# Edge sweeps written out tile by tile, zero writes moved under the sum over x, and fp32 products in two sweeps of a graph network kernel

## What was changed

Every sweep is written out (200 tiles, no hardware loop, no register offsets) by `slot_sweep`, in which stages run at fixed lags of tiles behind each other; all indices are converted once at its start. The zeros are written in `sum_x`, from the same time as its gathers; its scatters run 52 tiles behind, from a ring of 60 kept sums, and wait for the zeros. In hop1 the term of the tile's own row is a TensorE product with a diagonal matrix `keep`, and the carry goes into row 0 of the gathered rows; in hop2 the half row is a product with the diagonal matrix `half` and no longer a VectorE operation. In hop2 and gcn2 (`whole`) the turned rows are kept as one fp32 copy and each product is one fp32 matmul, not `mm3`. Root, inverse and shift of the norm are taken for four tiles at a time. The core of the diff:

```diff
-            v.memset(zeros[:, :], 0.0).then_inc(blank, 1)        # setup, ZERO_COLS = 2048
-                sp.dma_start(flat[lo:lo + n, :], zeros[0:n, :]).then_inc(zeroed, 16)
+def sum_x(nc, g):                                               # ZERO_COLS = 512
+        @block.sync
+        def _(sp):
+            sp.wait_ge(blank, 1)
+            for lo in range(0, zero_rows, P):
+                sp.dma_start(flat[lo:lo + n, :], zeros[0:n, :]).then_inc(zeroed, 16)
+            def gather(t):
+                wait(pool, summed, t.k - T8 + 1)
+                pool.indirect_dma_start(rows[:, t.b8, 0:D], None, g.x, ...)
+            def scatter(t):
+                if t.k == 0:
+                    wait(pool, zeroed, 16 * zero_n)
+                wait(pool, kept_ready, t.k + 1)
+                wait(pool, scattered[t.b8], t.k // T8 * 16)
+                pool.indirect_dma_start(g.agg_table, ..., kept[:, t.k % SUMS_KEPT, :], ...)
+            slot_sweep(ET, [(0, gather), (SCATTER_LAG, scatter)])
...
+def edge_sweep(nc, g, phase, table, index, coef, states, self_coef, weights=(), whole=False, ...):
+            def total(t):
+                out = sums_ps[t.k % 3][:, 0:D]
+                wait(pe, emptied, t.k - 2)
+                if halves:
+                    pe.matmul(out, half[:, :], state[1][:, t.b16, :], start=True, stop=False, ...)
+                if not products:
+                    pe.matmul(out, keep[:, t.m, :], state[0][:, t.b16, :], start=True, stop=False, ...)
+                wait(pe, same_ready, t.k + 1)
+                wait(pe, carried, t.k)
+                pe.matmul(out, same[:, t.m, :], rows[:, t.b8, :], start=products and not halves, stop=True, ...)
...
+                    if whole:
+                        ins = pe.matmul(out, high[:, t.m, c, :], w[:, c % KC, :], start=False, ...)
+                    else:
+                        ins = mm3(pe, out, (high[:, t.m, c, :], low[:, t.m, c, :]), ...)
...
+            slot_sweep(ET, [(3, total)] + ([(8, layer), (5, turn)] if products else []))
...
+            stages = [(6, keep_turned), (3, carry)] if products else [(3, carry), (4, take_sums)]
+            stages += [(17, normalize), (12, root)] if norm else ([(9, finish)] if products else [])
...
-        edge_layer(nc, g, "hop1", g.x2_table[0:N + EP + T8, :], ROW_Z, C_APPNP, [x2], D_KEEP, result=h1)
-        edge_layer(nc, g, "hop2", g.x2_table, ROW_H, C_APPNP, [h1, x2], D_HALF2, [g.wl2], True, 0,
-                   result=x3, norm=True)
-        edge_layer(nc, g, "gcn1", g.x3_table, ROW, C_GCN, [x3], DIS2, [g.wg0, g.wres], False, 1, result=y1)
-        edge_layer(nc, g, "gcn2", g.y1_table, ROW, C_GCN, [y1, x3], DIS2, [g.wg1, g.wres], False, 2,
-                   norm=True)
+        edge_sweep(nc, g, "hop1", g.x2_table[0:N + EP, :], ROW, C_APPNP, [x2], D_KEEP, result=h1)
+        edge_sweep(nc, g, "hop2", g.x2_table, ROW_H, C_APPNP, [h1, x2], D_HALF2, [g.wf_l2], True, True, 0, x3, True)
+        edge_sweep(nc, g, "gcn1", g.x3_table, ROW, C_GCN, [x3], DIS2, [g.wg0, g.wres], False, False, 1, y1)
+        edge_sweep(nc, g, "gcn2", g.y1_table, ROW, C_GCN, [y1, x3], DIS2, [g.wf1, g.wf_res], True, False, 2, None, True)
```

More of the change, by code:

```diff
@@ L46 @@
 BIG = 1e30
-ZERO_COLS = 2048
+ZERO_COLS = 512
 SKIP = float(1 << 23)
-(KEY, SRC, DSTG, SCAT, ROW, ROW_H, C_APPNP, C_GCN, D_HALF, D_KEEP, D_HALF2, DIS2, EW, LAST, ROW_Z) = range(15)
+(KEY, SRC, DSTG, SCAT, ROW, ROW_H, C_APPNP, C_GCN, D_HALF, D_KEEP, D_HALF2, DIS2, EW, LAST) = range(14)
 NFIELD = 16
@@ L213, in _ @@
                 sp.dma_start(out, src, allow_slow_non_contiguous=True).then_inc(load_e, 16)
[L214 to L217, removed]
-                sp.dma_start(flat[lo:lo + n, :], zeros[0:n, :]).then_inc(zeroed, 16)
-            sp.dma_start(g.x2_table[N + g.EP:N + g.EP + T8, :], zeros[0:T8, 0:D]).then_inc(zeroed, 16)
             sp.wait_ge(iotas, 3)
-            sp.wait_ge(blank, 8)
+            sp.wait_ge(blank, 7)
             sp.dma_start(g.node_table.rearrange("(p r) c -> p (r c)", p=g.NTP),
@@ L346, in _ @@
                     link(v.tensor_copy(st_l2t[:, k, n * P:(n + 1) * P], ps[:, 2 * k + n, 0:P]))
-            for w, src in ((g.w1, st_w1), (g.w2, st_w2), (g.wl2, st_l2t), (g.wg0, st_g0), (g.wg1, st_g1),
+            for w, src in ((g.w1, st_w1), (g.w2, st_w2), (g.wl2, st_l2t), (g.wg0, st_g0),
                            (g.wres, st_res), (g.ws0, st_s0), (g.ws1, st_s1)):
@@ L353, in _ @@
                 link(v.tensor_copy(g.wgat[:, :, D + s * H:D + (s + 1) * H], st_at[:, :, s * P:s * P + H]))
+            for w, src in ((g.wf_l2, st_l2t), (g.wf1, st_g1), (g.wf_res, st_res)):
+                link(v.tensor_copy(w[:, :, :], src))
             link(v.tensor_copy(bias_high[:, :, :], brow[:, :, 0, :]))
@@ L379, in _ @@
                                  ).then_inc(w_turned, 1)
[L385 to L405, removed]
@@ L408 @@
[L408 to L427, removed]
@@ L430, in tile_loop @@
[L430 to L448, removed]
@@ L451 @@
[L451 to L544, removed]
-            v.wait_ge(self.gathered[t.b - t.m + b], t.d17)
-        v.tensor_scalar(self.next_index[:, t.b - t.m:t.b + 1],
-                        self.g.edge_fields[:, bass.ds(t.at(1) + (T8 - MS + 1), MS), self.index], 1.0, None, ALU.mult
-                        ).then_inc(self.index_ready, 1)
-    def pe_sum(self, pe, t, emptied):
-        pe.wait_ge(self.same_ready[t.m], t.now)
-        pe.wait_ge(emptied[t.m], t.back(MS).now)
-        if self.split:
-            first = isinstance(t.s, int) and t.s == 0 and t.b == 0
-            self.wait_rows(pe, t)
-            ins = pe.matmul(self.ps[t.m][:, 0:D], self.same[:, t.m, :], self.rows[:, t.b, :], start=True, stop=first,
-                            skip_group_check=True)
-            if not first:
-                last = t.back(1)
-                pe.wait_ge(self.carried[last.m], last.now)
-                ins = pe.matmul(self.ps[t.m][:, 0:D], self.same[0:1, t.m, :], self.carry[0:1, last.m, :], start=False,
-                                stop=True, skip_group_check=True)
-            ins.then_inc(self.summed_in_psum[t.m], 1)
-            return
-        if isinstance(t.s, int) and t.s == 0 and t.b == 0:
-            self.wait_rows(pe, t)
-        else:
-            pe.wait_ge(self.carried[t.back(1).m], t.back(1).now)
-        pe.matmul(self.ps[t.m][:, 0:self.width], self.same[:, t.m, :], self.rows[:, t.b, :], start=True, stop=True,
-                  skip_group_check=True).then_inc(self.summed_in_psum[t.m], 1)
@@ new lines, with _, gather, scatter @@
+SCATTER_LAG = 52
+SUMS_KEPT = 60
+def sum_x(nc, g):
+    ET, N = g.ET, g.N
+    W = D + 2
+    with ExitStack() as ctx:
+        m = Memory(nc, ctx, "sum")
+        row_index = m.sb("row_index", [P, ET], I32)
+        to_index = m.sb("to_index", [P, ET], I32)
+        zeros = m.sb("zeros", [P, ZERO_COLS])
+        rows = m.sb("rows", [P, T8, W])
+        same = m.sb("same", [P, MS, P])
+        kept = m.sb("kept", [P, SUMS_KEPT, D])
+        sums_ps = [m.ps(f"sums{k}", [P, 512]) for k in range(MS)]
+        blank = m.sem("blank")
+        zeroed = m.sem("zeroed")
+        index_ready = m.sem("index_ready")
+        gathered = m.sems("gathered", T8)
+        scattered = m.sems("scattered", T8)
+        counts_ready = m.sem("counts_ready")
+        same_ready = m.sem("same_ready")
+        summed = m.sem("summed")
+        carried = m.sem("carried")
+        kept_ready = m.sem("kept_ready")
+        deg_ready = m.sem("deg_ready")
+        zero_rows = N * D // ZERO_COLS
+        zero_n = -(-zero_rows // P)
+        block = ctx.enter_context(nc.Block())
+        @block.sync
+        def _(sp):
+            sp.wait_ge(blank, 1)
+            flat = g.agg_table.rearrange("(a r) d -> a (r d)", r=ZERO_COLS // D)
+            for lo in range(0, zero_rows, P):
+                n = min(P, zero_rows - lo)
+                sp.dma_start(flat[lo:lo + n, :], zeros[0:n, :]).then_inc(zeroed, 16)
+            sp.wait_ge(zeroed, 16 * zero_n)
+        @block.gpsimd
+        def _(pool):
+            limit = pool.alloc_register("sum_limit")
+            pool.reg_mov(limit, N - 1)
+            pool.wait_ge(index_ready, 2)
+            def gather(t):
+                wait(pool, summed, t.k - T8 + 1)
+                pool.indirect_dma_start(rows[:, t.b8, 0:D], None, g.x,
+                                        bass.IndirectOffsetOnAxis(row_index[:, t.k:t.k + 1], 0)
+                                        ).then_inc(gathered[t.b8], 16)
+            def scatter(t):
+                if t.k == 0:
+                    wait(pool, zeroed, 16 * zero_n)
+                wait(pool, kept_ready, t.k + 1)
+                wait(pool, scattered[t.b8], t.k // T8 * 16)
+                pool.indirect_dma_start(g.agg_table, bass.IndirectOffsetOnAxis(to_index[:, t.k:t.k + 1], 0),
+                                        kept[:, t.k % SUMS_KEPT, :], None, bounds_check=limit, oob_is_err=False
```

(61 more changed lines are left out.)

501 lines of the change are left out of this document (236 added, 265 removed).

## The program it belongs to

```python
# layer 0 (GIN):   the "sum over x" is neigh
neigh = segment_sum(x[src], dst, N)
h = relu(((1 + eps) * x + neigh) @ W1 + b1) @ W2 + b2      # then batch norm
# layer 1 (GAT):   8 heads, softmax over the edges of each destination
# layer 2 (APPNP): "hop1" and "hop2", self loops in norm
for _ in range(2):
    h = 0.5 * segment_sum(norm[:, None] * h[src], dst, N) + 0.5 * x
out = relu(h) @ W.T + b
# layer 3 (GCN):   "gcn1" and "gcn2"
for l in range(2):
    agg = segment_sum(norm[:, None] * (x @ W[l])[src], dst, N) + b[l]
    x = relu(agg + x @ resW + resb)
```

## Baseline

| | us |
|---|---|
| time, median of 3 runs (6348.89 to 6355.39) | 6352.75 |
| the profiled execution's own time | 6360.23 |
| its span | 6358.5 |

### Its profile

How to read it: one execution, slowest core, us unless ns; L and a number is a source line. 1 busy time by engine, 2 the same in 40 slices (tenths; PEclk the granted TensorE clock), 3 DMA queues, 4 the chain that set the end, 5 groups by cost and what they waited for, 6 DMA issues and landing times. The chain is left out here.

```text
span 6358.5 us, 115251 instructions
## 1 busy us (share of the span) xinstructions
PE 5153.7 (81%) x29774; PEld 4125.0 (65%) x29774; DVE 4214.2 (66%) x12333; ACT 3353.2 (53%) x6762; POOL 3201.2 (50%) x3294
## 2 busy tenths in 40 slices
PE   0444599999994999999997888799965569998887
PEld 0111488888873888888887777644344458887776
DVE  2333355555544999999995877733388875558887
ACT  0111255555553888888884766611155545555555
POOL 0677544566663555555555766344333323336665
PEclk9999999999996999999999999855599999999999
DMA  8322343444433666666663444355555544544554
GB/s 347 104 87 92 97 136 133 130 133 136 130 117 135 254 253 254 253 254 254 253 254 130 130 123 125 98 174 171 167 174 179 177 153 158 158 148 143 158 162 134
DMA packets 407839, 1060.05 MB, mean 167 GB/s; under 512 B 87521, under 2 KB 91571, under 8 KB 401316
## 3 DMA queue, kind: packets, MB, share of 16 engines
q1 hardware_dynamic: 295514, 835.13, 37.1%
q0 software_dynamic: 105600, 220.64, 12.6%
q10 hardware_dynamic: 6580, 2.64, 0.2%
HBM read 557.64 MB, written 517.16 MB: 169 GB/s over the span
## 5 line engine op out<-in xcount | busy, mean ns | idle before, releaser
L1965 POOL TENSOR_SCALAR dense_rows<-dense_raw,dense_mom,dense_dev 128x256 f32<-128x256 f32 x391 | 473.3, 1224 | 645.5 <-DVE dense_shift L1898 645.5
L495 POOL DMA_INDIRECT hop_rows<-x_table,hop_next_index x400 | 380.9, 952 | 731.4 <-DVE hop_next_index L546 540.0
L570 PE MATMUL sum_sums_psum<-sum_rows,sum_same 128*128 128x258 f32 x400 | 239.8, 703 | 414.0 <-ACT sum_rows L511 274.9
L102 PE MATMUL gin_y_psum<-gin_hid_high,half_w 128*128 128x512 f32 x1568 | 522.6, 403 | 0.8 <-DVE gin_hid_low L1439 0.7
L102 PE MATMUL gin_hid_psum<-gin_x_high,half_w 128*128 128x512 f32 x1568 | 499.2, 390 | 2.4 <-DVE gin_x_low L1444 2.4
L570 PEld LDWEIGHTS sum_sums_psum<-sum_rows,sum_same 128*128 128x128 f32 x400 | 100.2, 311 | 553.3 <-issue 553.3
L1439 DVE TENSOR_TENSOR gin_hid_low<-gin_hid,gin_hid_high 128x512 fp32r<-128x512 f32 x392 | 261.5, 688 | 266.4 <-ACT gin_hid_high L1470 266.1
L1876 DVE BATCH_NORM_STATS2 dense_stats<-dense_raw 128x6 f32<-128x256 f32 (+1 forms) x1173 | 412.4, 414 | 10.1
L779 DVE TENSOR_TENSOR gcn_turned_low<-gcn_turned_psum,gcn_turned_high 128x512 fp32r<-128x512 f32 x400 | 275.1, 688 | 215.6 <-ACT gcn_turned_high L691 215.6
L1464 ACT ACTIVATE gin_hid<-gin_hid_psum,all_b_col 128x512 f32<-128x512 f32 x392 | 269.7, 688 | 238.4 <-DVE gin_hid_low L1439 171.9
L495 POOL DMA_INDIRECT gcn_rows<-x_table,gcn_next_index x200 | 189.7, 948 | 328.3 <-DVE gcn_next_index L546 246.3
(11 more groups left out here) (286 smaller groups left out, 17848.0 us busy)
## 6 DMA issues: line engine op xcount, KB each, us to landing
x_table<-dense_rows SPq DMA_DIRECT2D x291, 512.0 KB, 2.7
hop_state<-x_table SPq DMA_DIRECT2D x300, 256.0 KB
x_table<-hop_res SPq DMA_DIRECT2D x200, 256.0 KB, 2.7
gcn_state<-x_table SPq DMA_DIRECT2D x200, 256.0 KB
gin_x<-in_x_dram SPq DMA_DIRECT2D x97, 512.0 KB
gin_agg<-agg_table SPq DMA_DIRECT2D x97, 512.0 KB
y_table<-gin_y SPq DMA_DIRECT2D x97, 512.0 KB
dense_y<-y_table SPq DMA_DIRECT2D x97, 512.0 KB
```

The costliest lines, as they stand in the source:

```text
L102: m = pe.matmul(out, lhs[a], rhs[b], start=first and n == 0, stop=last and n == 2, skip_group_check=True)
L495: pool.indirect_dma_start(self.rows[:, t.b, 0:D], None, self.table, bass.IndirectOffsetOnAxis(self.next_index[:, t.b:t.b + 1], 0)).then_in ...
L570: pe.matmul(self.ps[t.m][:, 0:self.width], self.same[:, t.m, :], self.rows[:, t.b, :], start=True, stop=True, skip_group_check=True).then_ ...
L1965: ins = pool.tensor_scalar(rows2[0:t.parts, t.par, r, :], raw[0][0:t.parts, r, :], mom[0:t.parts, 0, r, 0:1], dev12[0:t.parts, 1, 1, r:r + 1],
```

## Timing with the edit

The edit saved 8.0% of the run time.

The kernel after takes 5847.47 us (5838.33 to 5857.59, 8 runs) against 6354.07 us for the kernel before on the same chips: a ratio of 0.9196, 95% interval 0.9182 to 0.9211, so 507 us less. The forecast was 6,035 us with a range down to 5,930.

A forecast was written before the change was run, and what follows sets the result against it. It took GpSimd to pace the sum over x, TensorE the first hop and first GCN sweep, VectorE the second hop. 6,353 - 100 - 170 - 60 - 10 + 45 gave about 6,058, lowered to 6,035 us; range 5,930 to 6,180.

The forecast's parts named there:

- the first hop's clock: First hop: if products over 128 partitions bring the full clock, 1.45 us a tile, 290 us for 460, 170 saved.
- TensorE's price of a tile in the second hop and the last GCN sweep: TensorE at 2.65 us a tile in the second hop, 60 saved; about 3.35 in the last GCN sweep, 45 lost.
- What was there before: TensorE's time before: 1.73 us a tile in the second hop, 85% of 3.12 us in the last GCN sweep.
- A product more: Second hop: TensorE gains one product a tile, priced at 0.57 us.
- The exchange of three fp32r products for one fp32 product: Second hop and last GCN sweep: 0.57 us against three records of 0.13, 0.18 more for each exchange.
- The fp32 products: Last GCN sweep: TensorE pays four times 0.18 us, about 3.35 a tile, 45 us lost.
- The zeros: Sum over x: gathers start without waiting for the zeros; 115 us off the setup, 15 given back, 100 saved.
- The first GCN sweep: First GCN sweep: TensorE-bound, keeps its products, 10 us saved.
- The other side: First hop at half clock saves nothing, fp32 chunks cost 0.3 us more, zeros hold scatters 100 us: about 6,390; slower 0.05.

## Afterwards

### Why the prediction was right in direction and wrong in size

The forecast was 6,035 us (5,930 to 6,180), a gain of about 318 us; measured were 5847.47 us, a gain of 507.

**The largest part of the measured gain: the first hop's clock.** In the kernel before the first hop ran at a granted clock of 0.50 (1.2 GHz) with TensorE 100% busy, because every second product took its operands from one partition. With only that product widened to 128 partitions in the kernel before (the other 127 rows zeros), the clock was 1.00 (2.4 GHz) and the kernel took 6157.51 us against 6354.14: 197 of the 507 us by one product. The change has the same effect, since both its products in this hop take 128 partitions: about 203 us there. The forecast named this mechanism and gave it 170 us; it expected 1.45 us a tile, and the kernel after issues a gather each 1.25 us, at 0.98 of the DMA. That the clock would rise was right, though the forecast only said "if": no row of the kernel before shows it.

The Trainium skill, "TensorE: Matmul & The Clock Gate", Part 1, lists 2.4 GHz for a busy TensorE and 1.2 GHz for an idle one; by that rule the row with 100.00 us busy in 100 us at 0.50 would not be expected. The measurement decides: busy by its records was not enough, the number of partitions of one product changed it.

**The step that failed: TensorE's price of a tile in the second hop and the last GCN sweep.** The forecast took TensorE's busy time of the kernel before (1.73 and 2.65 us a tile), added 0.57 us for the new product in the second hop and 0.18 us for each whole fp32 product in place of three fp32r ones, and got 2.65 and 3.35 us a tile: 60 us gained and 45 lost. Measured were 176 and 66 us gained, 227 us away from the forecast, more than the whole miss; the rest nearly cancels (33 us more gained in the first hop, 8 in the first GCN sweep, 11 in the part not changed, 57 less in the sum over x). That VectorE held the second hop before, and that TensorE would hold both sweeps after, was right. All three terms of TensorE's sum were too large:

- What was there before. The first GCN sweep makes the same products a tile as the last one did before, and with TensorE full it takes 2.38 us (797 records in 100 us, 19 a tile), not 2.65. With three fp32r products put back into the kernel after, the second hop takes 1.90 us (684 records, 13 a tile), of which 0.43 are the new product: 1.47, not 1.73. In a dense stream the records of matmuls overlap (797 in 100 us, none of whose groups has a mean under 0.27 us); where TensorE waits in between they count in full. The Trainium skill, "Perfetto Trace Analysis", says so in its opening note: busy time of matmuls is a bad metric because they are pipelined. This case's trace agrees.
- A product more: 0.43 us, not 0.57. The 0.57 us were half of what a product took in the first hop at half the clock, 1.15 us from start to start. In a stream it would have been 0.86 there (an estimate, twice 0.43); in that hop each product began with its weight load. The Trainium skill, "FP8 and Floating Point Precision", TensorE Precision Notes, counts four passes for true fp32. An estimate from that page and 2.4 GHz is 256 columns times four, 0.43 us a product; the timeline of the second hop after has two such products starting 0.43 us apart, so the trace agrees:

```profile
4600.71 0.60 PE L537 MATMUL hop_sums_psum<-hop_state,hop_half 128*128 128x256 f32 x2
4601.14 0.59 PE L547 MATMUL hop_sums_psum<-hop_rows,hop_same 128*128 128x256 f32 x2
```

- The exchange of three fp32r products for one fp32 product: 0.081 us, not 0.18. With the first GCN sweep's 800 products exchanged too, that sweep took 559.0 us in place of 494.4, with TensorE at 100% in both.

With the measured terms the same sum closes: 1.47 + 0.43 + 2 times 0.08 is 2.06 us in the second hop, and 2.38 + 4 times 0.08 is 2.70 us in the last sweep; the stretches of the kernel after give 2.06 (534 records, 11 a tile) and 2.71 (554, 15 a tile).

**How the second hop came down by 176 us.** In the kernel before VectorE held it, at 2.94 us a tile, with no wait for another engine that the trace shows. From 582.7 us (first to last product of a turned row) the runs lead to 406.8 in steps: loops written out alone, 24 us; the half row moved to TensorE alone, 40. With these, with VectorE's copies of fields and indices gone and at the old lags and order of all engines, it took 487.9; that is 31 us more, which no run took alone. Long lags and norm scalars by fours together brought 87 us: about 43 for the scalars, and about 43 because VectorE's inverse no longer waits for ScalarE's root. VectorE's new order brought 24, and the whole fp32 products cost 30. Two of these depend on each other. Norm scalars by fours brought nothing in the new order of VectorE's operations (377.0 against 376.9), and the second hop of the kernel before has no wait for the root, since the half row stands between moments and inverse there: the wait comes when VectorE's order gets shorter at the old lags. With the half row moved alone it shows in half of the tiles, and so that run gained 40 us and not the 66 that 0.33 us a tile would be. In the last sweep the same step, long lags and scalars by fours, brought 60 us. There the wait was in the kernel before too: in 63% of the tiles the inverse starts within 0.06 us of the root's end.

**The fp32 products are not a gain.** The last sweep gained in spite of them: with three fp32r products put back in both sweeps the kernel took 5786.84 us, 61 less. The forecast had their sign right. It made a loss of the last sweep because it put TensorE at 3.35 us a tile, above the 3.12 of the whole tile before; at 2.71 it lies below.

**The zeros.** Forecast were 100 us, 115 off the setup and 15 given back; measured are 43. The first gather came after 48.6 us of waiting and not 177, which is 128 off. But the zeros still had to be written before the first scatter: 51 MB with gathers beside them, at 381 GB/s for both, until about 206 us, and GpSimd waited 69.4 us for that. After this the stage has GpSimd's old pace, one DMA each 1.28 us, 400 of them through one engine, and other idle time of GpSimd grew by some 20 us. In all 85 us were given back and not 15. No run took the zeros alone; this is read from the two traces.

**The first GCN sweep.** 10 us forecast, 18 measured; TensorE-bound before and after, as said. 6 of it came with the loops written out alone.

**The other side.** The forecast's strongest way to a slower kernel, a first hop that stays at half the clock, would have needed the clock to follow something else than the partitions; widening one product settled that. Its sum of 6,390 us does not come out of its terms either: without the first hop's gain, with six chunks a tile 0.12 us dearer and with 100 of the 115 us of the zeros given back, they make about 6,457.

### What to carry to other kernels

Look at the granted clock of each stage beside its busy share: a stage at 100% busy and half the clock may be cured by widening one product over all partitions, which made no record longer here. Price TensorE's tile from a stage in which its products stream, by records in 100 us over records a tile, and not from its busy time in a stage where it waits: TensorE's prices made 227 us of error here. Where another engine is at 85 to 90%, ask what ended its idle time. If it is its own operation ahead, the engine is the limit, and the distances from start to start say what an operation costs; if it is another engine, follow the ring before reordering, since a new order of VectorE's operations at the old lags made this kernel 223 us slower. An operation that waits for another engine's answer (here the inverse, for the root) wants a lag of whole tiles once little stands between question and answer.

### What the runs showed of the hardware that was not expected

- In the first hop TensorE's granted clock depended on the partitions of one product's operands. With products of 128 and of 1 partition in turn, records without a gap, it stayed at 0.50 through the whole first hop; with 128 and 128 it was 0.67 in the first 10 us of gathers and 1.00 in the next. The product from one partition was not shorter: 710 ns a record, against 715 for the one from 128 at the same clock.
- In the sum over x the rows say a clock of 1.00, yet a record of 258 columns takes 703 ns before and after, where one of 264 columns takes 433 in the GAT layer and one of 256 takes 378 to 403 ns in later sweeps at 1.00 and 715 at 0.50:

```profile
L570 PE MATMUL sum_sums_psum<-sum_rows,sum_same 128*128 128x258 f32 x400 | 239.8, 703 | 414.0 <-ACT sum_rows L511 274.9 <-DMA sum_rows<-in_x_dram,sum_next_index 139.2
L1024 PE MATMUL gat_sums_psum<-gat_rows,gat_same 128*128 128x264 f32 x400 | 139.9, 433 | 82.2 <-issue 48.8 <-DVE gat_rows L1145 33.4
```

  Its weight loads take 311 ns, as in the first hop at 0.50, and about 190 at 1.00. By its records that stage ran at half the clock too, with all 128 partitions in both operands and TensorE 46% busy, so the partitions are not the only thing that counts. The granted clock of a stretch should be held against the length of a known record.
- Two VectorE operations whose records last 0.42 us each start 0.33 us apart when the second reads nothing of the first, 0.45 when it reads its result (residual row, then statistics), in these two groups of lines, new order and old order at long lags:

```profile
4600.56 0.42 DVE L659 SCALAR_TENSOR_TENSOR hop_res<-hop_layer_psum,hop_state 128x256 f32<-128x256 f32 x1
4600.90 0.41 DVE L646 SCALAR_TENSOR_TENSOR hop_low<-hop_turned_psum,hop_high 128x256 fp32r<-128x256 f32 x1
4601.23 0.42 DVE L666 BATCH_NORM_STATS2 hop_stats<-hop_res 128x6 f32<-128x256 f32 x1
```

```profile
4601.00 0.42 DVE L659 SCALAR_TENSOR_TENSOR hop_res<-hop_layer_psum,hop_state 128x256 f32<-128x256 f32 x1
4601.45 0.43 DVE L666 BATCH_NORM_STATS2 hop_stats<-hop_res 128x6 f32<-128x256 f32 x1
4601.91 0.18 DVE L670 BATCH_NORM_AGGREGATE hop_moments<-hop_stats 128x2 f32<-128x6 f32 x1
```

- GpSimd leaves 0.30 us between indirect DMAs whether its waits are on registers in a loop or on constants in written out code: the first gathers of the sum over x start 1.25 us apart in both, and with scatters between them one DMA starts each 1.28 us in both.
